# Keys of the last attention projected behind the first attention's last units, and its key staging reordered

## The edit

The 13 early units leave passes 1 to 13. They follow steps 20, 22 and 24 of the last but one pass of `cross0` and steps 0, 2, ..., 18 of the last one. TensorE writes them into two of the banks that the maxima used, VectorE makes the first part, the difference and the second part, GpSimd the third; the parts lie in a ring of three slots in the query stages, and each unit goes out in one store instead of three. In setup, side 0's keys for pass 0 of `cross0` are staged behind the store of job 9, once jobs 0 to 7 are stored. Before `cross1` the keys of pass 0 alone are staged; those of passes 1 to 3 go out with their queries, after the query store.

```diff
-    a.early_step = 8
-    a.early_tile = a.step_tiles[a.early_step + 1][0]
-    a.early_pass = {1 + e: e for e in range(early_jobs)}
+    late = [(a.n - 2, t) for t in range(20, a.steps, 2)] + [(a.n - 1, t) for t in range(0, a.steps, 2)]
+    a.early_at = {at: e for e, at in enumerate(late[:early_jobs])}
...
-        early_whole = xT[:, 0:BANK]
-        early_parts = [xn[:, 4 * b:4 * b + 2, :].rearrange("p t d -> p (t d)").bitcast(BF16) for b in range(2)]
-        early_parts.append(z[:, 0:2, :].rearrange("p t d -> p (t d)").bitcast(BF16))
+        EARLY_RING = 3
+        EARLY_BANK = A_BANK + 2
+        early_parts = [qa_stage.rearrange("p s n -> p (s n)")[:, 3 * BANK * b:3 * BANK * (b + 1)] for b in range(2)]
+        early_parts.append(qb_stage[:, 0:2, :].rearrange("p s n -> p (s n)")[:, 0:3 * BANK])
+        early_parts = [parts.rearrange("p (t n) -> p t n", t=3) for parts in early_parts]
+        early_rests = [z[:, QT:NT, :].rearrange("p t d -> p (t d)"), xT[:, BANK:N]]
...
 # SyncE
-            def stage_keys(a, j):
+            def stage_keys(a, j, *sides):
...
-                for side, (first, count) in enumerate(a.side_keys):
+                for side in sides or range(a.sides):
+                    first, count = a.side_keys[side]
...
                 sp.wait_ge(sem("early_part3"), e + 1)
-                for part in range(3):
-                    sp.dma_start(cross1.k_dram[part, :, c0:c0 + n],
-                                 early_parts[part][:, 0:n]).then_inc(sem("early_stored"), DMA)
+                sp.dma_start(cross1.k_dram[:, :, c0:c0 + n].rearrange("a p c -> p a c"),
+                             early_parts[e % EARLY_RING][:, :, 0:n]).then_inc(early_stored(e), DMA)
...
                 for j in range(a.ring):
-                    if a is cross0:
+                    if j >= 1:
                         stage_keys(a, j)
+                    elif a is cross0:
+                        stage_keys(a, j, 1)
                     stage_queries(j)
                 put_maxima(0)
...
                         store_out(j - 1)
-                    if j in a.early_pass:
-                        store_early(a.early_pass[j])
                     if j + 1 < a.n:
                         put_maxima(j + 1)
+                    if j >= a.n - 2:
+
+                        for e in a.early_at.values():
+                            if (e < 5) == (j == a.n - 2):
+                                store_early(e)
...
                         store_job(sp, a, i)
                         if i == 3:
                             load_mask_row()
+                        if i == 9:
+
+                            wait_stored(sp, a, 0, 8)
+                            stage_keys(a, 0, 0)
...
-                    sp.wait_ge(sem("early_stored"), len(EARLY) * 3 * DMA)
-                    for j in range(cross1.ring):
-                        stage_keys(cross1, j)
+                    early_all_stored(sp)
+                    stage_keys(cross1, 0)
 # GpSimd: third part behind the last pass's maxima; clear_queries waits for all early stores
+                for e in a.early_at.values():
+                    split_early(e)
                 sum_second()
 # ScalarE: take_early and early_part2 and their calls removed
 # VectorE
+            def split_early(e):
+
+                _, _, n = EARLY[e]
+                src, parts, rest = ps[:, EARLY_BANK + e % 2, 0:n], early_parts[e % EARLY_RING], early_rests[e % 2]
+                dve.wait_ge(sem("early_psum"), e + 1)
+                if e == 0:
+                    dve.wait_ge(sem("expert_consts"), 1)
+                if e >= 2:
+                    dve.wait_ge(sem("early_part3"), e - 1)
+                if e >= EARLY_RING:
+                    dve.wait_ge(early_stored(e - EARLY_RING), e // EARLY_RING * DMA)
+                link(nc.vector.tensor_copy(parts[:, 0, 0:n], src))
+                ins = tt(rest[:, 0:n], src, parts[:, 0, 0:n], ALU.subtract)
+                ins.then_inc(sem("early_rest"), 1)
+                dve.wait_ge(sem("early_rest"), e + 1)
+                nc.vector.tensor_copy(parts[:, 1, 0:n], rest[:, 0:n]).then_inc(sem("early_part2"), 1)
...
                 finish_first()
+                for e in a.early_at.values():
+                    split_early(e)
                 finish_second()
...
-            dve.wait_ge(sem("early_stored"), len(EARLY) * 3 * DMA)
+            dve.wait_ge(sem("early_part3"), len(EARLY))
 # TensorE
                     _, c0, keys = EARLY[e]
-                    use = early_use(e)
                     if e == 0:
                         pe.wait_ge(sem("early_weight_in"), DMA)
-                    bank_free(use)
-                    mm(ps[:, b_bank(a, use), 0:keys], flat(W["k_cross1"]),
-                       ctxT[:, c0:c0 + keys]).then_inc(sem(a.name + "_scores"), 1)
+                        pe.wait_ge(sem(a.name + "_max_read"), a.n * n)
+                    if e >= 2:
+                        pe.wait_ge(sem("early_rest"), e - 1)
+                    mm(ps[:, EARLY_BANK + e % 2, 0:keys], flat(W["k_cross1"]),
+                       ctxT[:, c0:c0 + keys]).then_inc(sem("early_psum"), 1)
...
-                        if t == a.early_step and j in a.early_pass:
-                            project_early(a.early_pass[j])
+                        if (j, t) in a.early_at:
+                            project_early(a.early_at[j, t])
```

More of the change, by code:

```diff
@@ L182, in cross_plan @@
                 a.uses.append(("turn", j + 1))
-            if i == a.early_tile and j in a.early_pass:
-                a.uses.append(("early", a.early_pass[j]))
             a.uses.append(("tile", j, i))
@@ L187, in cross_plan @@
     a.before = {kind: list(itertools.accumulate((use[0] == kind for use in a.uses), initial=0))
-                for kind in ("turn", "tile", "early")}
+                for kind in ("turn", "tile")}
     n, banks = len(a.max_units), ceil_div(a.key_tiles, 4)
@@ L442, in turn_use @@
             return a.use_of["turn", j]
-        def early_use(e):
-            return cross0.use_of["early", e]
         def pair_turn_use(a, j):
@@ L551, in transformer, with early_stored, early_all_stored @@
         EARLY = cross1.early_jobs
+        def early_stored(e):
+            return sem(f"early_stored{e % EARLY_RING}")
+        def early_all_stored(engine):
+            for e in range(len(EARLY) - EARLY_RING, len(EARLY)):
+                engine.wait_ge(early_stored(e), (e // EARLY_RING + 1) * DMA)
         def acc_free(j):
@@ L875, in split_early @@
                 _, _, n = EARLY[e]
-                whole = early_whole[:, 0:n]
-                pool.wait_ge(sem("early_taken"), e + 1)
-                nc.gpsimd.tensor_tensor(whole, whole, early_parts[0][:, 0:n], ALU.subtract).then_inc(sem("early_rest"), 1)
+                parts, rest = early_parts[e % EARLY_RING], early_rests[e % 2]
                 pool.wait_ge(sem("early_part2"), e + 1)
-                nc.gpsimd.tensor_tensor(early_parts[2][:, 0:n], whole, early_parts[1][:, 0:n],
+                nc.gpsimd.tensor_tensor(parts[:, 2, 0:n], rest[:, 0:n], parts[:, 1, 0:n],
                                         ALU.subtract).then_inc(sem("early_part3"), 1)
@@ L1000, in cross_attention @@
                         stage_values(a, a.passes[j + 1][0], (j + 1) % 2)
-                    if j in a.early_pass:
-                        split_early(a.early_pass[j])
                     if j + 1 < a.n:
@@ L1011, in clear_queries @@
                 pool.wait_ge(sem("cross0_scores"), tile_use(cross0, cross0.n - 1, cross0.key_tiles - 1) + 1)
+                early_all_stored(pool)
                 for q in (qa_stage, qb_stage):
@@ L1092, in take_values @@
                 last.then_inc(sem("values_ready"), 1)
-            def take_early(e):
-                _, _, n = EARLY[e]
-                use = early_use(e)
[L1098 to L1114, removed]
             def short_attention(a):
@@ L1195, in cross_attention @@
                     for i in range(a.key_tiles):
[L1196 to L1200, removed]
                         if i == a.turn_tile and j + 1 < a.n:
@@ L1227, in _ @@
                     layer_norm(0, 1)
-                    act.wait_ge(sem("early_part3"), len(EARLY))
                     turned(0)
@@ L1855, in bank_free @@
                     if free >= 1:
-                        for kind, done in (("tile", a.name + "_probs"), ("turn", a.name + "_max_rows"),
-                                           ("early", "early_taken")):
+                        for kind, done in (("tile", a.name + "_probs"), ("turn", a.name + "_max_rows")):
                             if a.before[kind][free]:
```

## The program it belongs to

```python
x = x + L0_xattn(layernorm(x), ctx_1024, mask, ...)      # cross attention, 6404 keys, masked
x = x + L0_ffn(layernorm(x), ...)                         # self attention, then 8 experts, top 2
x = x + L1_xattn(layernorm(x), ctx_1024, ...)             # causal self attention, cross attention, dense ffn
x = x + L1_ffn(layernorm(x), ...)                         # 8 experts, top 2, and a shared one

# L1_xattn: 1024 queries, model width 128, 16 heads of 8
x = input_tensor
sa = _mha(x, x, x, Wq1, Wk1, Wv1, bv1, causal=True)
x = _layernorm(sa + input_tensor, g1, be1)
ca = _mha(x, encoder_output, encoder_output, Wq2, Wk2, Wv2, bv2, causal=False)
x = _layernorm(x + ca, g2, be2)
ffn = jax.nn.relu(x @ Wf1 + bf1) @ Wf2 + bf2
return _layernorm(x + ffn, g3, be3)
```

## Where the time went without the edit

| | |
|---|---|
| time, median of 3 runs | 2662.55 us (2660.16 to 2666.42) |
| profiled execution, its own time | 2663.5 us |
| its span | 2661.8 us |
| TensorE (PE) busy | 2357.4 us, 89% |
| VectorE (DVE) busy | 2327.7 us, 87% |
| ScalarE (ACT) busy | 2150.3 us, 81% |
| GpSimd (POOL) busy | 296.5 us, 11% |
| chain that ended last | PE 70%, DVE 16%, ACT 7%, issue 3%, SyncE's queue 2%, DMA 2% |

### Its profile

The page is one execution under the profiler, slowest core; times in us unless marked ns, Lnnn a source line. Parts: engine busy times, 40 slices in busy tenths (PEclk is TensorE's granted clock), DMA queues, the critical chain, the costliest instruction groups (busy, mean ns, idle before and its releaser), DMA issues.

```text
span 2661.8 us, 59106 instructions
## 1 busy us (share of the span) xinstructions
PE 2357.4 (89%) x23035; PEld 736.7 (28%) x23035; DVE 2327.7 (87%) x2618; ACT 2150.3 (81%) x4104; POOL 296.5 (11%) x849
## 2 busy tenths in 40 slices
PE   5899999999999999489758748999999999999986
PEld 2322222222222222222222222222222222222224
DVE  4999999999999996499747759999999999999935
ACT  3599999999999999479617717999999999999971
POOL 3211111201000000200014300000000100000000
PEclk8899999999999999789879978999999999999998
DMA  6011212111111010111121210111001110011000
GB/s 192 22 50 52 56 45 48 58 41 32 39 34 30 30 30 8 63 44 38 35 83 43 65 60 16 30 38 37 30 30 31 39 34 30 30 32 39 9 3 8
DMA packets 73771, 108.75 MB, mean 41 GB/s; under 512 B 13717, under 2 KB 54402, under 8 KB 73498
## 3 DMA queue, kind: packets, MB, share of 16 engines
q1 hardware_dynamic: 68202, 98.21, 12.0%
q0 software_dynamic: 2032, 3.61, 0.9%
q10 hardware_dynamic: 3264, 3.15, 0.4%
HBM read 72.69 MB, written 23.48 MB: 36 GB/s over the span
## 4 chain that ended last, share of the span: by engine, by line
PE 70%; DVE 16%; ACT 7%; issue 3%; SPq 2%; DMA 2%; POOL 1%; ACTq 0%; DVEq 0%
PE ps L1643 69%; DVE maxima L1388 13%; ACT probs L1185 4%; ACT probs L1142 1%; SPq L617 1%; DVE maxima L1345 1%; DMA q_cross<-probs 1%; SPq L547 0%; DVE stats L1281 0%; DMA q_stages<-q_cross 0%; PE ps L1649 0%; SPq L700 0%; DMA k_self<-probs 0%; POOL probs L887 0%; DVE z L1297 0%
## 5 line engine op out<-in xcount | busy, mean ns | idle before, releaser
L1388 DVE TENSOR_REDUCE maxima<-ps 128x1 f32<-128x920 f32 x1792 | 1894.2, 1110 | 96.1 <-PE ps L1643 92.6
L1185 ACT ACTIVATE probs<-ps 128x512 f32<-128x512 f32 (+1 forms) x3264 | 1762.6, 594 | 131.6 <-PE ps L1643 128.8
L1643 PE MATMUL ps<-probs,v_stage 128*16 128x256 f32 x14208 | 1156.0, 392 | 0.7 <-ACT acc_out L1174 0.4
L1643 PE MATMUL ps<-k_stages,q_stages 64*128 64x460 bf16 (+2 forms) x4032 | 754.1, 372 | 156.8 <-DVE maxima L1388 61.7
L1643 PE MATMUL ps<-q_stages,k_stages 64*128 64x512 bf16 (+1 forms) x3712 | 724.7, 380 | 46.1 <-ACT probs L1142 17.7
L1643 PEld LDWEIGHTS ps<-k_stages,q_stages 64*128 64x128 bf16 x4032 | 193.5, 93 | 1014.8 <-issue 566.5
L1643 PEld LDWEIGHTS ps<-probs,v_stage 128*16 128x16 f32 x14208 | 236.5, 94 | 417.6 <-issue 361.0
L1345 DVE TENSOR_REDUCE maxima<-ps 128x2 f32<-128x1024 f32 (+1 forms) x224 | 239.9, 1106 | 67.5 <-PE ps L1643 64.1
L1142 ACT ACTIVATE probs<-ps 128x512 f32<-128x512 f32 x448 | 224.2, 555 | 50.5 <-PE ps L1643 48.7
L1643 PEld LDWEIGHTS ps<-q_stages,k_stages 64*128 64x128 bf16 x3712 | 187.6, 93 | 277.6 <-ACT probs L1185 79.6
L893 POOL COPY v_stage<-by_key 128x400 f32<-128x400 f32 x64 | 33.0, 516 | 970.7 <-PE ps L1643 874.0
(11 more groups left out here) (236 smaller groups left out, 887.9 us busy)
## 6 DMA issues: line engine op xcount, KB each, us to landing
q_stages<-q_cross SPq DMA_DIRECT2D x256, 48.0 KB
k_stages<-k_cross SPq DMA_DIRECT2D x64, 150.2 KB
k_stages<-k_cross SPq DMA_DIRECT2D x64, 150.0 KB
scratch<-acc_out SPq DMA_DIRECT2D x496, 16.0 KB
k_stages<-k_cross SPq DMA_DIRECT2D x64, 100.1 KB
k_stages<-k_cross SPq DMA_DIRECT2D x64, 100.0 KB
q_stages<-q_self SPq DMA_DIRECT2D x60, 96.0 KB
k_cross<-probs SPq DMA_DIRECT2D x12, 384.0 KB, 3.6
```

What stands on the lines that cost most here:

```text
L1185: return nc.scalar.activation(probs[0:m, probs_slot(a, j, i), :], ps[0:m, b_bank(a, use), :], ACT.Exp, scale=float(E) ** -0.5)
L1388: nc.vector.tensor_reduce(maxima[:, at, seg:seg + 1], ps[:, A_BANK + 2 * (g % 2):A_BANK + 2 * (g % 2) + 2, 0:a.segment], AX_XY, ALU.max).t ...
L1643: return nc.tensor.matmul(out_, lhsT, rhs, start=start, stop=stop)
```

## Measured

The kernel now needs 0.96% less time.

| | before | after |
|---|---|---|
| time, median | 2664.12 us (4 runs) | 2638.55 us (4 runs, 2636.52 to 2639.36) |
| span of the profiled execution | 2661.8 us | 2636.5 us |
| ratio after / before | | 0.9904, 95% interval 0.9887 to 0.9922 |

The account below looks back on a forecast made before the run. It took TensorE, VectorE and ScalarE as all nearly full inside the two long attentions. Its terms, -21 + 10 + 3 - 15 - 2 = -25 us, gave 2637 us, range 2626 to 2648.

Parts of the forecast that it names:

- The setup part: In setup, three key transfers sent ahead were to save about 2 us.
- Passes 1 to 13 rid of their units: First long attention: thirteen units at 1.63 us each leave the path, -21 us.
- The units at the end: Last passes of the first attention: the moved units cost 0.6 to 1.0 us each, +10 us.
- stalls of the ring: End of the first attention: three staging buffers, sharing a queue with eight output stores, may stall TensorE, +3 us.
- The forecast way to slower: End of the first attention: units wait for store landings, thirteen at 5 us cost 65, about 2689 us; slower 0.04.
- The queries of the last attention: Before the last attention: six key transfers ahead bring queries 11 us sooner by landing, about 4 by issue, -15 us.

## Looking back

### Why the prediction was right, and where its terms were off

The forecast was 2637 us with 2626 to 2648 as its range; 2638.55 us came out. The main cause of the gain is the order of transfers before the last attention, six key transfers ahead of the query stores instead of 24: with that part alone the kernel is 20.9 us faster (ratio 0.992), of 25.6 us for the whole change. The move of the thirteen units alone gives 8.8 us (interval 5.6 to 13.1). The setup part alone, three of the first pass's key transfers sent ahead of the last key stores, loses 3.5 us by its ratio (interval 1.1 to 5.9). The three add up to 26.2 us.

Passes 1 to 13 rid of their units, forecast 21 us: right. The traces show 19.7 us, 1.51 us a unit instead of 1.63. The twelve units of 512 keys cost 1.61 us each (twelve passes take 380.86 us before, from 125.22 us, and 361.60 after, from 127.71 us). The thirteenth has 260 keys and costs about 1.0 us, which the forecast counted as a full one. About 0.5 us goes to the later passes, which are that much slower in the trace after.

The units at the end, forecast 10 us for TensorE's work and 3 us for stalls of the ring: right in sum, 12.7 us measured, and half wrong in kind. With everything but the projections left out, the end is still 10.4 us longer than before: TensorE, not a wait, sets that part. The other 2.3 us are not the ring's. In the trace after, VectorE waits for a store's landing once, 1.5 us, and for its last unit it waits on TensorE, 0.71 us, so that wait was made good. But its last sums for the second half stand behind the thirteen units, so that the output product, which stood ready with its operands long before its turn in the old kernel (VectorE had written attT 9 us ahead), now waits 1.46 us for them, as the timeline after shows:

```profile
1069.31 3.45 DVE L1258 TENSOR_TENSOR scratch<-scratch 120x512 f32<-120x512 f32 x3
...
1072.80 3.35 DVE L1416 RECIPROCAL scratch<-scratch 120x512 f32<-120x512 f32 x1
...
1076.19 0.69 DVE L1258 TENSOR_TENSOR attT<-scratch 120x512 f32<-120x512 f32 x1
...
1076.93 1.39 PE L1645 MATMUL ps<-w_o_cross,attT 120*128 120x128 f32 x8 [1.46 <-DVE attT L1258]
```

After this wait TensorE runs at a lower granted clock for a while. It is 1.00 up to 1076 us, then 0.93, 0.50 (half of full speed, 1.2 GHz) and 0.72 in the three windows of 2 us from 1076 to 1082 us:

```profile
1078.00:1080.00 2.00, 2.00 (x22) 0.75 (x25) 1.71 (x4) 0.00 (x0) 1.16 (x1) 0.50 0.01 4
```

In the kernel with the projections alone it stays at 1.00 from 1060 to 1082 us. From the start of the output product to the start of ScalarE's next copy it takes 5.12 us after and 4.35 us there, as in the kernel before. The wait of 1.46 us and these 0.77 us make 2.23 of the 2.3 us.

The forecast way to slower, thirteen units paced by a store's landing at 5 us each, did not come: stores overlap across the three slots, and the units keep their 3.01 us for two steps.

The queries of the last attention, forecast 15 us (11 by the landing of their store, 4 by its issue): the mechanism was right, the size too small; 20.5 us. Three terms make it up, read from the end of GpSimd's third part of the queries to the first maximum. The first of three query stores waited 2.56 us for SyncE's queue, which the forecast left out. From the first store's issue to the last one's it took 6.14 us and takes 0.97; the forecast counted only the 4.84 us of the second, which it took for the whole store. The landing fell by 12.8 us (15.52 to 2.73), not by 11, since the kind of store that it was compared with, before the second attention, is slower in itself: 4.54 us in the trace after, where this one takes 2.73. With 18 key transfers ahead instead of 24 the landing was still 14.55 us and the kernel took 2653.2 us, 10.8 us of the gain lost, although the last had been issued 5.4 us before the store. The Trainium skill, page "DMA: Bandwidth & Descriptors", section "Why a DMA increments its semaphore by 16 and not by 1", says that a hardware-queued transfer runs on the largest number of engines up to 16 that divides the outermost sizes (other than 1) of both sides. By that rule a key transfer of three parts into 24 rows runs on 3 engines, by estimate 0.19 of the 16; the trace agrees in kind, with a DMA share of 0.17 while the six transfers ran. Which engines carried them no run here shows.

The setup part, forecast 2 us of gain: this is the step that failed, and in sign: the kernel with this part alone was 1.1 to 5.9 us slower, and its first pass began 1.2 us later in the mean of four traces with it against four without. The three transfers sent ahead do save three issues, and shorten the landing of the queries, 7.89 to 4.94 us. But the last key stores, which everything waits for, were then still to come, and land in 10.3 instead of 5.0 us behind them. It is the same kind of cost that the other half of the change takes away before the last attention, and the forecast had the argument and did not turn it on the setup.

### What to carry to other kernels

A store that the next stage waits for should not be issued while a file of prefetches is still draining. Count the file by what its transfers take to drain (here 1.6 us each, 1.7 to 1.8 with the store behind them), not by what they take to issue (0.63 us), and send ahead only as many as drain before the store is ready. Another queue for the store was not tried, and it is no sure way out: stores on ScalarE's queue took 10.9 us while SyncE's queue sent keys. Work that is moved from a full stage to its end costs there what its bottleneck engine spends on it, less that engine's idle time; here 0.80 of the 1.51 us a unit came back, and of the 19.7 us won in the passes 7.0 were left once the last sums had waited too.

### What the runs showed of the hardware

Transfers of 50 to 150 KB into 8 to 24 partitions, issued every 0.63 us, drain at 1.6 us each in a long row. From the first issue to the last completion event of the keys it is 38.54 us for 24 and 28.88 us for 18, and 11.25 us for six, 1.9 us each. While the six ran, from 1519 to 1526 us, the 16 DMA engines were busy for 0.17 of their time.

With up to 18 in a row the queue issued one in 0.63 us (11.25 us for 18). For 24 it needed 19.34 and 19.48 us in two kernels; in the kernel before the first 18 took 11.3 us and the last six 8.0. Why, no run here shows.

Three stores issued 5.4 us after the last of 18 such transfers were complete 14.55 us after the last store's issue, instead of 2.73. Of their 48 completion events 42 came within 5.1 us of it and six 11.6 us after it or later.

Behind a wait of 1.46 us TensorE's granted clock was 0.50 from 1078 to 1080 us, where the kernel without that wait kept 1.00.
